# VectorE-only work of a round of eight steps put in other places of its queue

## The chip, the cores and the metric

The kernel runs on one core of one Trainium2 chip. The metric is device time in microseconds (us) for one launch; lower is better. Five engines work side by side, each through its own queue in order: PE (TensorE), DVE (VectorE), ACT (ScalarE), Pool (GpSimd) and SP, which issues DMAs. Semaphores, counted up by one engine and waited for by another, are the only order between queues.

## The reference, cut to what matters

One transformer block on x of 32 batches of 256 tokens by 128 channels, all in float32:

```
h = layernorm(x) * (1 + ca) + sa
q, k, v = h @ W_q, h @ W_k, h @ W_v            # 16 heads of 64
a = sigmoid(h @ W_gate + b_gate)
S = a_t * S + k_t (x) v_t ;  o_t = q_t . S     # a gated linear recurrence over the tokens
x = x + ga * (o @ W_o)
h = layernorm(x) * (1 + cb) + sb
probs = sigmoid(h @ router_w.T + routing_bias); the best 2 of 8 experts, scores normalised
x = x + gb * (shared expert(h) + sum over the two of score * expert(h))
```

sa, ca, ga, sb, cb and gb come from a small modulation of c, one row for each batch.

## The kernel before, in words

The first three quarters of the time are the attention. It runs in **16 rounds**; a round has two batches, a batch has four "duos" of head pairs, so a round has **eight steps**, s = 0 to 7, and step number d counts through all 128. Rounds 0, 1, 2 and 15 are written out, rounds 3 to 14 are a hardware loop. Every engine has a function `round_of_steps` which lists its work of the eight steps; the order in it is the order of the engine's queue. While round i does attention for its own batches, it also does the layer norm, the router and the choice of experts for the tokens of round i - 1 (from round 1 on the norm, "one"; from round 2 on the choice, "two"). After the attention come the shared expert and the blocks of routed tokens, which the change doesn't touch.

One step on each engine, with the lines by which the profile names them:

- **PE**: `attend(d-1)` (16 matmuls, L1638), `scores(d)` (L1623), the gate projection of step d+2 (L1535 to L1537 into z_bank), some small extra (the router's logits in step 0, a transpose in 1 and 5, `ranks` in 4, a transpose of the normed rows in 6 and 7), the q and k projection of step d+1 (L1535 to L1537 into qk_banks), `values` (L1578 to L1580) and `output` (L1649). The extras write to vo_bank, the PSUM bank that `values` writes next, so `values` waits until they are read: in step 4 for `s_pos`, which DVE raises when it has read the ranks.
- **DVE**: `first_head(d)` masks scores (L1196, L1198; waits for `scores(d)`), `products(d+1)` multiplies q and k by the gates (L1188, twice; waits for PE's projection), `scans(d+2)` makes the running products of gates (L1176, L1181; waits for Pool's `gates`). Between these stand the small pieces that the change moves: `logits` (L1115, reads the router's PSUM), `normalise` (L1020, xn for the next batch's attention), `split_h` (L1026, L1028), `moments` (L1009, L1013), `choose` (L1124 to L1134, best two experts), `weigh` (L1139 to L1148), `moments2` (L1093, L1097), `places` (L1156 to L1168: ranks from PSUM to row numbers; its second instruction, L1160, writes next_row and raises `s_pos`) and `normalise2` (L1109: four tiles of new_rows, two for each batch; each pair raises `s_xn2`).
- **ACT** copies PSUM and computes exponentials and tanh. `second_head` (L785, L786) copies the second head's scores to A.
- **Pool**: `mask_second_head(d)` (L510, twice; waits for ACT; PE's `attend(d)` waits for it), `growth` (L600) and `gates(d+2)` (L593, L595). Its extras: `logits_exp` in steps 1 and 2 (L576), `update_x` in 3 and 7 (L614, L617), `inverse_std` in 0 and 4, `scatter_rows` (L584, indirect DMAs, two in each of steps 5, 6, 7 and 0), and `h_rows` (L567 copy, L569 multiply, L571 add: scales and shifts the rows that `normalise2` made). `h_rows` for the first batch stands at the end of step 5, for the second at the start of step 6.

The few lines of Pool's `round_of_steps` on which its order in steps 5 and 6 rests (its waits are in the functions: `h_rows` for u waits for `s_xn2` of that u):

```
if s == 6 and one:
    h_rows((i - 1) * 2 + 1, i - 1, 1, i)
if s >= 5 and two:
    scatter_rows(i - 1, s_fill, (i - 1) * 16, ((0, 1), (2, 3), (4, 5))[s - 5])
mask_second_head(d)
...
if s == 5 and one:
    h_rows((i - 1) * 2, i - 1, 0, i)
```

Of the kernel before, what the change touches and what calls it, by code (L numbers as in the profile page):

```python
# [21 lines left out]
DUOS = PAIRS // 2  # L22
# [20 lines left out]
def block_kernel(nc, x, W_q, W_k, W_v, W_gate, b_gate, W_o, shared_gate, shared_up, shared_down,  # L43
# [11 lines left out]
    with ctx:  # L55
        def sb(name, shape, dt=f32):
            return ctx.enter_context(nc.sbuf_tensor(name, shape, dt))

        def sem(name):
            return ctx.enter_context(nc.semaphore(name))  # L60
# [24 lines left out]
        def ends(wide, chunk):  # L85
# [97 lines left out]
        dest = sb("dest", [P, TOP * PT], i32)  # L183
# [71 lines left out]
        s_r, s_lg, s_le, s_rt, s_pick, s_rk, s_pos, s_pl, s_dest = (sem(n) for n in (  # L255
            "router_psum", "logits_ready", "logits_exp", "routing_step", "experts_picked", "ranks_psum", "ranks_read",
            "place_step", "places_ready"))
# [730 lines left out]
        def _(dve):  # L988
# [10 lines left out]
            def alone(semaphore, count):  # L999


                count = count if isinstance(count, int) else dve.to_reg(count)
                dve.wait_ge(s_ident, 1)
                dve.wait_ge(semaphore, count)  # L1004
# [39 lines left out]
            for k in range(2):  # L1044
                ps = QK[1][:, k * B:(k + 1) * B]
                last = v.tensor_scalar(mod[:, k, :], ps, float(k % 2), None, ALU.add)
# [39 lines left out]
            def moments2(b, u, k):  # L1086
                alone(s_xu, b + 2)
                moments_again(b, u, k)
# [12 lines left out]
            def normalise2(b, u, k):  # L1101
                if u == 0:
                    if not (isinstance(k, int) and k == 1):
                        alone(s_yc, k * 16 - 16)
                    alone(s_rs2, k)
                for n in range(CHUNKS):
                    m = u * CHUNKS + n
                    rows = xs[:, ds(b * CHUNKS + n, 1), :].rearrange("p a d -> p (a d)")
                    ins = v.tensor_scalar(new_rows[:, m, 0:D], rows, mv2[:, m, 0:1], rstd2[:, m:m + 1],  # L1109
                                          ALU.subtract, ALU.mult)  # L1110
                ins.then_inc(s_xn2, 1)

            def logits(k, read=LG):
                alone(s_r, k)
                v.tensor_tensor(lg[:, :, :], read.rearrange("p (n e) -> p n e", n=PT),  # L1115
                                rbias[:, :].rearrange("p (a e) -> p a e", a=1).broadcast_to([P, PT, E]), ALU.add).then_inc(s_lg, 1)

            def chosen(k, count):
                alone(s_rt, (k - 1) * 6 + count)

            def choose(k):

                alone(s_le, k * PT)
                v.tensor_scalar(lg_1[:, :, :], lg_e[:, :, :], 1.0, 1.0, ALU.mult, ALU.add).then_inc(s_rt, 1)  # L1124
                chosen(k, 1)
                v.reciprocal(pr[:, :, :], lg_1[:, :, :]).then_inc(s_rt, 1)
                chosen(k, 2)
                for n in range(PT):
                    ins = v.max(top[:, n, :], pr[:, n, :])
                ins.then_inc(s_rt, 1)  # L1130
                chosen(k, 3)
                for n in range(PT):
                    v.max_index(top_i[:, n, :], top[:, n, :], pr[:, n, :])
                v.tensor_tensor(tsum[:, :], top[:, :, 0], top[:, :, 1], ALU.add).then_inc(s_rt, 1)  # L1134
# [12 lines left out]
                chosen(k, 6)  # L1147
                v.tensor_tensor(picked[:, :, :], pick[:, 0, :, :], pick[:, 1, :, :], ALU.add).then_inc(s_pick, 1)  # L1148

            def places(k, where=dest):  # L1150

                def step(count):
                    alone(s_pl, (k - 1) * 3 + count)

                alone(s_rk, k)
                v.tensor_tensor(place_e[:, :, :], RANK[:, 0:PT * E].rearrange("p (n e) -> p n e", n=PT),  # L1156
                                next_row[:, :].rearrange("p (a e) -> p a e", a=1).broadcast_to([P, PT, E]),
                                ALU.add).then_inc(s_pl, 1)
                step(1)
                v.tensor_tensor(next_row[:, :], next_row[:, :], RANK[:, PT * E:(PT + 1) * E], ALU.add).then_inc(s_pos, 1)  # L1160
                for t in range(TOP):
                    ins = v.tensor_tensor(place_k[:, t, :, :], pick[:, t, :, :], place_e[:, :, :], ALU.mult)
                ins.then_inc(s_pl, 1)
                step(2)
                v.tensor_reduce(place_f[:, :, :], place_k[:, :, :, :], AX.X, ALU.add).then_inc(s_pl, 1)
                step(3)
                alone(s_e0, k)
                v.tensor_copy(where[:, :], place_f[:, :, :].rearrange("p t n -> p (t n)")).then_inc(s_dest, 1)  # L1168

            def scans(d):  # L1170

                alone(s_a, d + 1)
                if not (isinstance(d, int) and d == 0):
                    alone(s_gm, d)
                    alone(s_kt, d)
                v.tensor_tensor_scan(G[:, 0:WIDE - 1], gi_t[:, 0:WIDE - 1], cap[:, 0:WIDE - 1], 1.0, ALU.mult, ALU.min)  # L1176
                alone(s_at, d + 1)
                if not (isinstance(d, int) and d == 0):
                    alone(s_kx, d)
                    alone(s_qt, d)  # L1180
                v.tensor_tensor_scan(F[:, 0:WIDE - 1], ga_t[:, 0:WIDE - 1], restart[:, 0:WIDE - 1], 1.0, ALU.mult, ALU.add).then_inc(s_fg, 1)  # L1181

            def products(d):

                alone(s_fg, d + 1)
                alone(s_qk, d + 1)
                for out, off, wide, signal in ((kt, T, G, s_kt), (qt, 0, F, s_qt)):
                    v.tensor_tensor(out[:, :, :].rearrange("p u (c t) -> p u c t", c=CHUNKS),  # L1188
                                    QKS[:, :, off:off + T].rearrange("p u (c t) -> p u c t", c=CHUNKS),
                                    wide.rearrange("p (u c x) -> p u c x", u=2, c=CHUNKS)[:, :, :, 0:P], ALU.mult).then_inc(signal, 1)  # L1190

            def first_head(d):
                alone(s_sx, d + 1)
                blocks = A[:, 0, :, :, :].rearrange("p u c t -> p (u c t)")
                mask = causal[:, :, :].bitcast(i32).rearrange("p c t -> p (c t)")
                v.copy_predicated(blocks[:, 0:4 * P], mask[:, 0:4 * P], S[:, 0:4 * P])  # L1196
                alone(s_ax, d * 2 + 1)
                v.copy_predicated(blocks[:, 4 * P:6 * P], mask[:, P:3 * P], S[:, 4 * P:6 * P]).then_inc(s_am, 1)  # L1198

            def round_of_steps(i, last):  # L1200
                one = not (isinstance(i, int) and i < 1)
                two = not (isinstance(i, int) and i < 2)
                for s in range(2 * DUOS):
                    half, e = s // DUOS, s % DUOS
                    b, d = i * 2 + half, i * 2 * DUOS + s
                    more = not (last and half == 1)
                    first_head(d)
                    if s == 3 and two:
                        choose(i - 1)
                    if s == 5 and one:  # L1210
                        for u in range(2):
                            normalise2((i - 1) * 2 + u, u, i)
                    if e == 0 and more:
                        normalise(b * CHUNKS + CHUNKS, s_rs, b + 2, s_xn)
                    if s == 0 and two:
                        logits(i - 1)
                    if e == 1 and more:
                        split_h((1 - half) * T, b + 2)
                    if s == 4 and two:
                        places(i - 1)  # L1220
                    if not (last and s == 2 * DUOS - 1):
                        products(d + 1)
                    if s == 3 and two:
                        weigh(i - 2, i - 1)
                    if s == 3 and one:
                        moments2(b - 1, 1, i)
                    if s == 7:
                        moments2(b - 1, 0, i + 1)
                    if e == (3 if isinstance(b, int) and b == 0 else 2) and not last:
                        if isinstance(b, int) and b == 0:  # L1230
                            dve.wait_ge(s_x_rest, 16)
                        moments(b * CHUNKS + 2 * CHUNKS, b + 3)
                    if s == 3 and not one:
                        split_shared_expert()
                    if not (last and s >= 2 * DUOS - 2):
                        scans(d + 2)
# [101 lines left out]
            with growing(dve):  # L1338
# [47 lines left out]
                with dve.Fori(0, ROUNDS) as r:  # L1386
                    k = r + 1 + AGAIN
# [548 lines left out]
```

## Time and profile before

| | |
|---|---|
| three timed runs | 1336.66 us median (1334.47 to 1336.96) |
| the profiled execution | 1335.02 us; its span, first to last instruction, 1332.9 us |
| PE | busy 91% of the span |
| DVE, Pool, ACT | busy 78%, 71%, 54% |
| mean granted PE clock | 0.979 of full speed |

Busy shares are means over a program of unlike stages. Times inside a run are counted from the span's start; the rounds of the loop lie between about 200 and 940 us and repeat each 61.6 us. The rows below are from round 8 (about 509.6 to 571.2 us) where nothing else is said.

### The profile page before, as it was taken

Reading aid. Unit: us, or ns where it says so; the run is one execution under the profiler, and the core shown is the slowest. Engines: PE = TensorE matmul, PEld = TensorE weight load, DVE = VectorE, ACT = ScalarE, POOL = GpSimd, SP = SyncE. Lnnn points to the kernel's source line nnn. Section 1 sums busy time; section 2 is a strip of 40 time slices with the busy share of each in tenths; the row PEclk is TensorE's granted clock in tenths of the full one; section 3 lists DMA queues with packets and bytes.
Section 4 is the critical chain, followed back from the end, with each engine's and each line's share of the span. In section 5 each row is a group of like instructions: output and inputs, shape, how many; then the busy total and the mean of one; then the engine's idle time right before and its main releaser. Section 6 shows DMA issues by size and latency. Waiting matters only on the chain. (4 is left out here: it accounts for less than half of the span.)

```text
span 1332.9 us, 35442 instructions
## 1 busy us (share of the span) xinstructions
PE 1209.7 (91%) x10935; PEld 1063.2 (80%) x10935; DVE 1039.1 (78%) x2183; ACT 717.1 (54%) x1637; POOL 946.5 (71%) x1288
## 2 busy tenths in 40 slices
PE   5999999999999999998999999999989799999960
PEld 5888878888888878787888888887878688898850
DVE  7778788787878788888878787878766478887767
ACT  4666656556555556555555655655645345445420
POOL 4336687768696968778786969686876457777754
PEclk9999999999999999999999999999999999999995
DMA  8810202021120202020202112020202266666146
GB/s 247 240 69 2 90 22 87 25 85 58 47 98 7 101 8 97 10 95 20 85 24 85 63 42 101 4 101 8 99 26 92 70 189 193 191 178 182 61 155 224
DMA packets 88445, 119.30 MB, mean 90 GB/s; under 512 B 9652, under 2 KB 52327, under 8 KB 88384
## 3 DMA queue, kind: packets, MB, share of 16 engines
q1 hardware_dynamic: 79296, 101.47, 23.7%
q0 software_dynamic: 9088, 17.07, 3.7%
q8 instruction: 31, 0.51, 0.2%
q14 instruction: 30, 0.25, 0.1%
HBM read 50.29 MB, written 61.79 MB: 84 GB/s over the span
## 5 line engine op out<-in xcount | busy, mean ns | idle before, releaser
L1188 DVE TENSOR_TENSOR pairs<-qk_banks,pairs 128x512 f32<-128x512 f32 x256 | 164.5, 684 | 82.0 <-PE qk_banks L1537 81.5
L1638 PE MATMUL vo_bank<-A,shared 128*64 128x256 f32 (+1 forms) x2048 | 197.0, 335 | 27.5 <-POOL A L510 26.7
L710 POOL DMA_INDIRECT y_dram<-pairs,y_row x156 | 158.2, 1014 | 68.2 <-issue 43.9
L1176 DVE TENSOR_TENSOR_SCAN pairs<-pairs,shared 128x515 f32<-128x515 f32 x128 | 174.2, 1361 | 36.3 <-POOL pairs L593 30.1
L510 POOL TENSOR_SCALAR_AFFINE_SELECT A<-A 128x256 f32<-128x256 f32 x256 | 100.0, 416 | 136.3 <-ACT A L786 136.1
L1623 PE MATMUL score_banks<-pairs 64*128 64x128 f32 x2048 | 193.1, 286 | 3.2 <-ACT kx L779 3.2
L1638 PEld LDWEIGHTS vo_bank<-A,shared 128*64 128x64 f32 x2048 | 129.3, 138 | 81.7 <-issue 24.0
L1181 DVE TENSOR_TENSOR_SCAN pairs<-pairs,shared 128x515 f32<-128x515 f32 x128 | 167.8, 1311 | 0.0
L1623 PEld LDWEIGHTS score_banks<-pairs 64*128 64x128 f32 x2048 | 147.0, 189 | 25.7 <-issue 25.7
L584 POOL DMA_INDIRECT rows_dram<-token_rows,dest x120 | 124.9, 1041 | 58.3 <-issue 31.5
L767 ACT ACTIVATE shared<-vo_bank 128x512 f32<-128x512 f32 x128 | 76.5, 598 | 165.0 <-PE vo_bank L1638 165.0
L1535 PE MATMUL qk_banks<-h_hi,big 128*128 128x256 f32 x512 | 151.8, 297 | 0.0
L1537 PE MATMUL qk_banks<-h_hi,big 128*128 128x256 f32 x512 | 144.3, 282 | 0.0
L1649 PEld LDWEIGHTS y_bank<-wo,shared 128*128 128x128 f32 x1024 | 133.8, 191 | 13.1 <-ACT h_tile L792 1.1
L1536 PE MATMUL qk_banks<-h_lo,big 128*128 128x256 f32 x512 | 144.1, 281 | 0.0
L1649 PE MATMUL y_bank<-wo,shared 128*128 128x128 f32 x1024 | 135.1, 275 | 1.6 <-ACT h_tile L792 0.9
L758 ACT ACTIVATE shared<-vo_bank 128x512 f32<-128x512 f32 x128 | 76.5, 598 | 104.5 <-PE vo_bank L1580 104.5
L576 POOL TENSOR_TENSOR lg_e<-inv_e,lg 128x8 f32<-128x8 f32 x64 | 119.2, 1876 | 9.3 <-DVE lg L1115 9.3
L1196 DVE COPY_PREDICATED A<-causal,score_banks 128x512 f32<-128x512 int32 x128 | 93.7, 732 | 29.1 <-PE score_banks L1623 26.7
L746 ACT ACTIVATE pairs<-z_bank,neg_bg 128x256 f32<-128x256 f32 x256 | 107.6, 473 | 6.6 <-PE z_bank L1537 2.9
L785 ACT ACTIVATE A<-score_banks 128x256 f32<-128x256 f32 x128 | 49.2, 385 | 114.4 <-PE score_banks L1623 114.4
L752 ACT ACTIVATE pairs<-z_bank,half_bg 128x256 f32<-128x256 f32 x256 | 108.4, 486 | 0.0
(252 smaller groups left out, 3163.9 us busy)
## 6 DMA issues: line engine op xcount, KB each, us to landing
rows_dram<-pad_row SPq DMA_DIRECT2D x17, 2112.0 KB, 8.1
ga_all<-rows_dram SPq DMA_DIRECT2D x39, 264.0 KB
pairs<-y_dram SPq DMA_DIRECT2D x16, 512.0 KB
pairs<-in_L_ffn_gate_w_dram SPq DMA_DIRECT2D x39, 128.0 KB
pairs<-in_L_ffn_up_w_dram SPq DMA_DIRECT2D x39, 128.0 KB
ga_all<-in_L_ffn_down_w_dram SPq DMA_DIRECT2D x39, 128.0 KB, 2.2
mod_rows<-mod_rows_dram SPq DMA_DIRECT2D x32, 128.0 KB, 3.1
h_all<-h_tile SPq DMA_DIRECT2D x16, 256.0 KB, 2.3
```

The costliest lines, as they stand in the source:

```text
L576: g.tensor_tensor(lg_e[:, n, :], inv_e[:, n, :], lg[:, n, :], ALU.pow).then_inc(s_le, 1)
L584: g.indirect_dma_start(rows_dram, bass.IndirectOffsetOnAxis(ap=places[:, m:m + 1], axis=0), rows[:, m % PT, :], None, bounds_check=ROWS - ...
L710: g.indirect_dma_start(y_dram, bass.IndirectOffsetOnAxis(ap=y_row[:, u, n:n + 1], axis=0), y_out[:, u, n, :], None, bounds_check=TOKENS * ...
L1176: v.tensor_tensor_scan(G[:, 0:WIDE - 1], gi_t[:, 0:WIDE - 1], cap[:, 0:WIDE - 1], 1.0, ALU.mult, ALU.min)
L1181: v.tensor_tensor_scan(F[:, 0:WIDE - 1], ga_t[:, 0:WIDE - 1], restart[:, 0:WIDE - 1], 1.0, ALU.mult, ALU.add).then_inc(s_fg, 1)
L1188: v.tensor_tensor(out[:, :, :].rearrange("p u (c t) -> p u c t", c=CHUNKS), QKS[:, :, off:off + T].rearrange("p u (c t) -> p u c t", c=CHU ...
L1535: t.matmul(dst, hi, m_hi, start=True, stop=False)
L1536: t.matmul(dst, hi, m_lo, start=False, stop=False)
L1537: return t.matmul(dst, lo, m_hi, start=False, stop=True)
L1623: last = t.matmul(S[:, first:first + P], keys[rows, :], queries[rows, :], start=True, stop=True)
L1638: last = t.matmul(VO[h * DK:(h + 1) * DK, u * T + k * P:(u + 1) * T], v_sb[:, k, vcols], blocks.rearrange("p c t -> p (c t)"), start=(k == ...
L1649: last = t.matmul(Y[:, k * D:(k + 1) * D], oT[:, u * T + k * P:u * T + (k + 1) * P], wo[:, 2 * e + u, :], start=(e == 0 and u == 0 and k = ...
```

## The change: what it does

In DVE's `round_of_steps` the small pieces stand in other places; no piece is added, removed or made different, and no other engine's order changes.

- `logits` (step 0) stands directly behind `first_head`, `normalise` (steps 0 and 4) behind `products`, not ahead of it.
- `split_h` (steps 1 and 5) stands behind `products`.
- `moments` of the second batch of a round's pair goes from step 2 to step 1 in the first half; in the second half it stays in step 6.
- `choose` goes from step 3, ahead of `products`, to step 2, behind `products`.
- `places` is cut in two: `rank_rows`, the two instructions that read PSUM, stands directly behind `first_head` in step 4; `destinations`, the rest, behind `products`.
- `normalise2`: its four instructions stood in step 5; now those of the first batch stand in step 5 and those of the second batch in step 6, both ahead of `products`.

```diff
-            def places(k, where=dest):
-
-                def step(count):
-                    alone(s_pl, (k - 1) * 3 + count)
+            def rank_rows(k):
 
                 alone(s_rk, k)
                 v.tensor_tensor(place_e[:, :, :], RANK[:, 0:PT * E].rearrange("p (n e) -> p n e", n=PT),
                                 next_row[:, :].rearrange("p (a e) -> p a e", a=1).broadcast_to([P, PT, E]),
                                 ALU.add).then_inc(s_pl, 1)
-                step(1)
+                alone(s_pl, (k - 1) * 3 + 1)
                 v.tensor_tensor(next_row[:, :], next_row[:, :], RANK[:, PT * E:(PT + 1) * E], ALU.add).then_inc(s_pos, 1)
+
+            def destinations(k, where=dest):
...
+            def places(k, where=dest):
+                rank_rows(k)
+                destinations(k, where)
...
                     first_head(d)
-                    if s == 3 and two:
-                        choose(i - 1)
-                    if s == 5 and one:
-                        for u in range(2):
-                            normalise2((i - 1) * 2 + u, u, i)
+                    if s == 0 and two:
+                        logits(i - 1)
+                    if s == 4 and two:
+                        rank_rows(i - 1)
+                    if s in (5, 6) and one:
+                        normalise2((i - 1) * 2 + s - 5, s - 5, i)
+                    if not (last and s == 2 * DUOS - 1):
+                        products(d + 1)
+                    if s == 4 and two:
+                        destinations(i - 1)
                     if e == 0 and more:
                         normalise(b * CHUNKS + CHUNKS, s_rs, b + 2, s_xn)
-                    if s == 0 and two:
-                        logits(i - 1)
                     if e == 1 and more:
                         split_h((1 - half) * T, b + 2)
-                    if s == 4 and two:
-                        places(i - 1)
-                    if not (last and s == 2 * DUOS - 1):
-                        products(d + 1)
+                    if s == 2 and two:
+                        choose(i - 1)
                     if s == 3 and two:
                         weigh(i - 2, i - 1)
...
-                    if e == (3 if isinstance(b, int) and b == 0 else 2) and not last:
+                    if s == (6 if half else 3 if isinstance(b, int) and b == 0 else 1) and not last:
```

DVE's queue in step 4 of round 2 (written out, so that no loop registers stand between), from `first_head` to `scans`, before:

```order
L1196 COPY_PREDICATED A<-causal,score_banks 128x512
L1198 COPY_PREDICATED A<-causal,score_banks 128x256
L1020 TENSOR_SCALAR xn<-xs,mv,rstd 128x128 x2
L1156 TENSOR_TENSOR place_e<-vo_bank,next_row 128x32
L1160 TENSOR_TENSOR next_row<-next_row,vo_bank 128x8
L1162 TENSOR_TENSOR place_k<-pick,place_e 128x32 x2
L1165 TENSOR_REDUCE place_f<-place_k 128x8
L1168 CAST dest<-place_f 128x8
L1188 TENSOR_TENSOR pairs<-qk_banks,pairs 128x512 x2
L1176 SCALAR_TENSOR_TENSOR pairs<-pairs,shared 128x515
L1181 SCALAR_TENSOR_TENSOR pairs<-pairs,shared 128x515
```

The same place of the same engine after the change, whose lines have other numbers:

```order
L1203 COPY_PREDICATED A<-causal,score_banks 128x512
L1205 COPY_PREDICATED A<-causal,score_banks 128x256
L1153 TENSOR_TENSOR place_e<-vo_bank,next_row 128x32
L1157 TENSOR_TENSOR next_row<-next_row,vo_bank 128x8
L1195 TENSOR_TENSOR pairs<-qk_banks,pairs 128x512 x2
L1165 TENSOR_TENSOR place_k<-pick,place_e 128x32 x2
L1168 TENSOR_REDUCE place_f<-place_k 128x8
L1171 CAST dest<-place_f 128x8
L1020 TENSOR_SCALAR xn<-xs,mv,rstd 128x128 x2
L1183 SCALAR_TENSOR_TENSOR pairs<-pairs,shared 128x515
L1188 SCALAR_TENSOR_TENSOR pairs<-pairs,shared 128x515
```

The instruction that writes next_row moved ahead of xn and ahead of `products`; xn and the making of dest moved behind `products`.

DVE's queue from step 5 (`first_head`) to `products` of step 6, the same round, before:

```order
L1196 COPY_PREDICATED A<-causal,score_banks 128x512
L1198 COPY_PREDICATED A<-causal,score_banks 128x256
L1109 TENSOR_SCALAR new_rows<-xs,mv2,rstd2 128x128 x4
L1026 CAST h_hi<-h_full 128x256
L1028 TENSOR_TENSOR h_lo<-h_full,h_hi 128x256
L1188 TENSOR_TENSOR pairs<-qk_banks,pairs 128x512 x2
L1176 SCALAR_TENSOR_TENSOR pairs<-pairs,shared 128x515
L1181 SCALAR_TENSOR_TENSOR pairs<-pairs,shared 128x515
L1196 COPY_PREDICATED A<-causal,score_banks 128x512
L1198 COPY_PREDICATED A<-causal,score_banks 128x256
L1188 TENSOR_TENSOR pairs<-qk_banks,pairs 128x512 x2
```

And there after the change:

```order
L1203 COPY_PREDICATED A<-causal,score_banks 128x512
L1205 COPY_PREDICATED A<-causal,score_banks 128x256
L1109 TENSOR_SCALAR new_rows<-xs,mv2,rstd2 128x128 x2
L1195 TENSOR_TENSOR pairs<-qk_banks,pairs 128x512 x2
L1026 CAST h_hi<-h_full 128x256
L1028 TENSOR_TENSOR h_lo<-h_full,h_hi 128x256
L1183 SCALAR_TENSOR_TENSOR pairs<-pairs,shared 128x515
L1188 SCALAR_TENSOR_TENSOR pairs<-pairs,shared 128x515
L1203 COPY_PREDICATED A<-causal,score_banks 128x512
L1205 COPY_PREDICATED A<-causal,score_banks 128x256
L1109 TENSOR_SCALAR new_rows<-xs,mv2,rstd2 128x128 x2
L1195 TENSOR_TENSOR pairs<-qk_banks,pairs 128x512 x2
```

Two of the four new_rows instructions moved from step 5 to step 6, behind `first_head` of step 6; h_hi and h_lo moved behind `products`.

Pool's queue from `mask_second_head` of step 5 to that of step 6 reads alike before and after:

```order
L510 AFFINE_SELECT A<-A 128x2x128 x2
L600 TENSOR_TENSOR xn<-pairs 128x2
L593 TENSOR_SCALAR pairs<-pairs 128x4x128
L595 TENSOR_SCALAR pairs<-pairs 128x4x128
L567 COPY new_rows<-token_ids 128x2
L569 TENSOR_TENSOR new_rows<-new_rows,mod_rows 128x2x128
L571 TENSOR_TENSOR new_rows<-new_rows,mod_rows 128x2x128
L567 COPY new_rows<-token_ids 128x2
L569 TENSOR_TENSOR new_rows<-new_rows,mod_rows 128x2x128
L571 TENSOR_TENSOR new_rows<-new_rows,mod_rows 128x2x128
L584 DMA rows_dram<-token_rows,dest 73216x132 x2
L510 AFFINE_SELECT A<-A 128x2x128 x2
```

Nothing moved here: the second three of new_rows (second batch) stand ahead of the two DMAs and of the mask of step 6.

## Rows read from the trace of the kernel before

**Rows 1.** Waits of the whole run: total us, times, longest us.

```profile
PE vo_bank L1638 <- POOL A L510: 26.7, 27, 2.4
...
PE vo_bank L1578 <- DVE next_row L1160: 25.0, 14, 2.2
```

**Rows 2.** Timeline of PE: start, us, line, tile, count, idle before and its releaser.

```profile
533.39 0.28 PE L1537 MATMUL qk_banks<-h_hi,big 128*128 128x256 f32 x1
...
542.81 0.50 PE L1578 MATMUL vo_bank<-big,h_hi 128*128 128x512 f32 x1 [1.94 <-DVE next_row L1160]
...
546.04 0.49 PE L1623 MATMUL score_banks<-pairs 64*128 64x128 f32 x4
...
560.17 1.52 PE L1638 MATMUL vo_bank<-A,shared 128*64 128x256 f32 x16 [1.25 <-POOL A L510]
```

**Rows 3.** Timeline of PE, step 4 of round 5 and step 6 of round 15.

```profile
356.47 0.50 PE L1578 MATMUL vo_bank<-big,h_hi 128*128 128x512 f32 x1 [1.93 <-DVE next_row L1160]
...
361.21 0.57 PE L1623 MATMUL score_banks<-pairs 64*128 64x128 f32 x4
...
989.13 2.54 PE L1638 MATMUL vo_bank<-A,shared 128*64 128x256 f32 x16 [2.37 <-POOL A L510]
```

**Rows 4.** Timeline of DVE, steps 0 to 4 of round 8.

```profile
510.56 0.58 DVE L1020 TENSOR_SCALAR xn<-xs,mv,rstd 128x128 f32 x2
...
519.56 0.52 DVE L1026 CAST h_hi<-h_full 128x256 fp32r<-128x256 f32 x1 [1.09 <-ACT h_full L763]
...
526.90 1.29 DVE L1188 TENSOR_TENSOR pairs<-qk_banks,pairs 128x512 f32<-128x512 f32 x2 [1.28 <-PE qk_banks L1537]
...
529.08 1.34 DVE L1176 TENSOR_TENSOR_SCAN pairs<-pairs,shared 128x515 f32<-128x515 f32 x1
...
532.42 0.41 DVE L1124 TENSOR_SCALAR lg<-lg_e 128x32 f32<-128x32 f32 x1
...
534.56 1.28 DVE L1188 TENSOR_TENSOR pairs<-qk_banks,pairs 128x512 f32<-128x512 f32 x2
...
540.21 0.72 DVE L1196 COPY_PREDICATED A<-causal,score_banks 128x512 f32<-128x512 int32 x1
...
541.14 1.25 DVE L1020 TENSOR_SCALAR xn<-xs,mv,rstd 128x128 f32 x2
542.31 0.18 DVE L1156 TENSOR_TENSOR place_e<-vo_bank,next_row 128x32 f32<-128x32 f32 x1
542.59 0.16 DVE L1160 TENSOR_TENSOR next_row<-next_row,vo_bank 128x8 f32<-128x8 f32 x1
```

**Rows 5.** Timeline of DVE, steps 5 and 6 of round 8.

```profile
548.73 1.64 DVE L1109 TENSOR_SCALAR new_rows<-xs,mv,rstd 128x128 f32 x4
550.28 0.28 DVE L1026 CAST h_hi<-h_full 128x256 fp32r<-128x256 f32 x1
...
550.94 1.28 DVE L1188 TENSOR_TENSOR pairs<-qk_banks,pairs 128x512 f32<-128x512 f32 x2
...
553.34 1.69 DVE L1181 TENSOR_TENSOR_SCAN pairs<-pairs,shared 128x515 f32<-128x515 f32 x1
554.96 0.72 DVE L1196 COPY_PREDICATED A<-causal,score_banks 128x512 f32<-128x512 int32 x1
```

**Rows 6.** Timeline of Pool, steps 5 and 6 of round 8.

```profile
551.45 0.18 POOL L567 COPY new_rows<-token_ids 128x2 f32 x1
...
552.48 1.47 POOL L571 TENSOR_TENSOR new_rows<-new_rows,mod_rows 128x256 f32<-128x256 f32 x1
553.89 1.12 POOL L567 COPY new_rows<-token_ids 128x2 f32 x1
...
555.86 0.74 POOL L571 TENSOR_TENSOR new_rows<-new_rows,mod_rows 128x256 f32<-128x256 f32 x1
...
559.16 0.77 POOL L510 TENSOR_SCALAR_AFFINE_SELECT A<-A 128x256 f32<-128x256 f32 x2
```

**Rows 7.** One window: PE, PEld, DVE, ACT, POOL busy, granted PE clock, DMA.

```profile
358.00:361.40 3.40, 3.40 (x21) 2.09 (x22) 2.78 (x3) 0.72 (x4) 2.06 (x2) 0.50 0.12 40
```

More of the change, by code:

```diff
@@ L1158, in places, with step @@
                                 ALU.add).then_inc(s_pl, 1)
-                step(1)
+                alone(s_pl, (k - 1) * 3 + 1)
                 v.tensor_tensor(next_row[:, :], next_row[:, :], RANK[:, PT * E:(PT + 1) * E], ALU.add).then_inc(s_pos, 1)
+            def destinations(k, where=dest):
+                def step(count):
+                    alone(s_pl, (k - 1) * 3 + count)
                 for t in range(TOP):
```

## The prediction

> **What bounds the kernel now.** I read the list of waits first, then the timeline of one loop round engine by engine, and in it only the places where PE stands still. PE is the busiest engine, and in the attention its steps follow each other without a gap, so what can be won or lost there is PE's idle time. Two kinds of wait recur in every round [rows 1]: `values` of step 4 waits for DVE's next_row (14 times, 25.0 us) and `attend` waits for Pool's mask (27 times, 26.7 us). In round 8 the first is 1.94 us, ahead of the matmul at 542.81, and the second is 1.25 us in step 6, ahead of 560.17 [rows 2]. Rounds 2 to 14 give 13 waits like the latter and round 15 one of 2.37 [rows 3]; what is left of the 26.7 is 8.1 for 13 waits in step 7, 0.62 each. The reader should see that DVE is late in step 4 and Pool in steps 6 and 7: two causes, and the change has a hand in both.
>
> **Step 4, what is taken away.** In step 4 DVE masks at 540.21, makes xn from 541.14, and only then reads the ranks, at 542.31 and 542.59; PE starts 0.22 us after the last of these [rows 2, 4]. Without the wait PE would have started at 542.81 - 1.94 = 540.87. Two things bring next_row forward. With xn behind `products`, 542.31 - 541.14 = 1.17 us go. And `choose` has left step 3: it took 534.56 - 532.42 = 2.14 us between `first_head` and `products`. `products` can now begin when PE's last projection matmul ends, at 533.39 + 0.28 = 533.67, say 533.8, which is 0.76 before 534.56; `first_head` of step 4 follows 0.76 earlier. next_row then starts at 542.59 - 1.17 - 0.76 = 540.66, PE at 540.88: the wait is gone. What hides `choose` now? It and the moments go into steps 1 and 2, where DVE had idled 1.09 and 1.28 us [rows 4]. `products` with moments took 529.08 - 526.90 = 2.18 us in step 2; `products` (1.29) with `choose` (2.14) take 3.43, so step 3's `first_head` comes about 1.25 late and ends near 532.42 + 1.25 = 533.67, just when PE is ready. If that cover fails, only the 1.17 stays. Gain per round: from 1.17 to 1.94, plus at most 0.2 for PE's slow first matmul after a wait (0.50 us at 542.81). I take 1.85.
>
> **Step 6, what is added.** Here the edit moves work onto Pool's path. `normalise2` for the second batch stood in step 5 and was done before 550.28; Pool's second `h_rows` started at 553.89, when Pool itself was free, and did not wait for DVE [rows 5, 6]. Now it stands behind `first_head` of step 6, and that behind PE's scores of step 6. Pool's queue is in order: behind the waiting `h_rows` stand its multiply and add, two indirect DMAs of `scatter_rows`, and the mask of step 6, for which PE's `attend` waits already. Step by step:
>
> `first_head` of step 6 starts at 554.96 [rows 5]; the next DVE instruction follows 541.14 - 540.21 = 0.93 later [rows 4], 555.9. The two new_rows instructions take 0.58, as the like pair at 510.56 [rows 4], or up to half of 1.64 [rows 5]; done at 556.5 to 556.7. Pool answers in 0.2 (as PE did above): `h_rows` from about 556.8. Alone it takes 552.48 - 551.45 + 0.74 = 1.77 [rows 6], and it meets there only `products`, which read PSUM; it ends at about 558.5. Before, it ended at 555.86 + 0.74 = 556.60, and the mask began 2.56 later, at 559.16; these 2.56 (two DMAs and their gaps) don't change. So the mask comes some 1.9 later. The rows of before hold a longer case: as contended as it was, the second half took 556.60 - 553.89 = 2.71, which makes the mask 2.8 late.
>
> The Trainium skill (SBUF — State Buffer, "SBUF: two separate sides") says that a VectorE instruction with two SBUF inputs and a GpSimd instruction take one shared port pair in turns, the later blocked until the other is done. The trace agrees: the copy that takes 0.18 alone took 1.12 and ended at 555.01, with DVE's scan, at 555.03 [rows 5, 6]. By that rule the moved `h_rows`, which meets no scan, keeps its 1.77, and the mask is 1.9 late, not 2.8.
>
> There is a second delay. `split_h` took 550.94 - 550.28 = 0.66 ahead of `products`, in time that PE's projection partly covered; behind `products` it stands ahead of the scans, and Pool's first `h_rows` (from 551.45) is just then at work, so `split_h` and the scans can lose up to another 0.7 or so to it (one add of 0.74). What `normalise2` frees in step 5, about 0.8, pays for most of it. I put 0.4 on the mask: 2.3 late, from 1.9 to 2.8. The wait in step 6 becomes 1.25 + 2.3 = 3.55 us. Step 7's wait (0.62) keeps its size, since Pool paces from mask to mask there and its work is the same.
>
> **PE's clock.** A longer wait has a price of its own. In round 5, directly behind the wait of 1.93, the granted clock was 0.50 from 358.0 to 361.4 [rows 7], that is 1.2 of 2.4 GHz; from `values` to the next `scores` took 361.21 - 356.47 = 4.74 us where round 8 took 546.04 - 542.81 = 3.23 [rows 2, 3]: 1.5 us lost. Of the twelve loop rounds with a wait of about 1.94 only this one fell; none of the 1.25 did; the one of 2.37 in round 15 did (its 16 matmuls took 2.54 us, not 1.52 [rows 2, 3]). A wait of 3.55 should fall in most rounds. Of the 1.5 us, 0.62 disappear in step 7's wait for Pool, which doesn't get longer. I charge 0.9 per round, from 0 to 1.5.
>
> The Trainium skill (TensorE: Matmul & The Clock Gate, "HAM oscillation — how this bites in real kernels") describes loops whose bursts of matmuls are parted by waits and that fall to half clock in each turn. At the present waits the trace shows it in one turn of twelve; by that page the longer wait would pay it in every turn.
>
> **The rest costs nothing that I can see.** `logits` reads PSUM as early as before. xn in step 0 now ends behind `products`, a few tenths before the scans; the next user is PE's transpose in step 1, and DVE's 1.09 of idle in step 1 takes the lateness [rows 4]; without that cover, 0.5 per round. `split_h` is needed by PE a step later. dest comes a few tenths earlier in time, and Pool is idle then. No DMA moves except those behind the mask's queue, above. The tail keeps its order.
>
> **The sum**, against the profiled execution of 1335.0: a loop round -1.85 + 2.3 + 0.9 = +1.35, twelve of them +16.2. Round 1 has the `h_rows` but no DMAs, so only about +0.5; round 2 about like the loop, +1.6; round 15 waits already 2.37 for the mask and is at half clock, +0.6. Round 5's fall behind step 4 goes, -1.5. Together +17.4: 1352.4. The median of the timed runs is 1.6 above the profiled execution, so 1354.
>
> **Rivals.**
> 1. *The wait comes, the clock holds.* For it: eleven of twelve waits of 1.94 did not fall. Against: that of 2.37 did. Then a loop round gives +0.45, in all 5.4 + 0.5 + 0.7 + 0.6 - 1.5 = +5.7: 1342; with the mask only 1.9 late, 1337.
> 2. *Faster.* Step 6 costs less than step 4 gives. The place is the mask of step 6; the point from which it decides is a mask late by less than step 4's gain, with no fall of the clock. With 1.9 late and the full 2.14 (wait and slow first matmul): -0.24 by twelve, -1.5 for round 5, +1 for rounds 1, 2 and 15: -3.4, 1333. For it: Pool loses the contended copy. Against: that is in the 1.9 already, and it needs the clock to hold.
> 3. *It doesn't do what it says.* Steps 1 and 2 don't hold the moved work, next_row stays late, the gain is 1.17 or less: 0.68 by twelve on top, about +8: 1362. For it: in my count step 3's `first_head` ends in the very hundredth in which PE is ready.
> 4. *Pool's lateness is spent elsewhere*, for example when the clock costs its whole 1.5 and the mask is 2.8 late: +2.45 by twelve and 2 more: near 1368.
>
> **How the numbers follow.** Forecast (1346 to 1360) 0.53, rival 1 (1335 to 1346, the lower end likelier since the mask's 1.9 is worked out and the rest estimated) 0.20, rival 2 0.09, rival 3 0.11, rival 4 0.07. A change of 0.2%, 2.7 us, is about what can be told from none here: below 1334.0 is rival 2, 0.09; between 1334.0 and 1339.3 two thirds of rival 1, 0.13; above, 0.78. The range leaves out rivals 2 and 4: 1336 to 1365; the forecast's own is 1346 to 1360.
>
> **What would show it.** Right: the wait of `values` for next_row under 0.3 us in every round; a new wait of Pool's new_rows copy for DVE's new_rows in step 6, some 2.5 to 3 us; `attend` of step 6 waiting 3 to 4 us for the mask; half clock behind it in most rounds; rounds of about 63.0 us, not 61.6. Wrong: Pool's copy not waiting, or rounds of 61.6 or less. What would make it wrong above all: a mask that comes on time because scores of step 6 or `first_head` come earlier than I have them.

## The result and the profile after

The change makes the kernel slower: 1359.43 us median of four timed runs (1359.02 to 1365.22), against 1336.81 (1334.47 to 1340.32) for the kernel before; the ratio is 1.0179 [1.0152, 1.0206]. The forecast was 1354, its own range 1346 to 1360.

| | before | after |
|---|---|---|
| the profiled execution | 1335.02 us | 1365.22 us |
| its span | 1332.9 us | 1363.1 us |
| mean granted PE clock | 0.979 | 0.952 |
| DVE, Pool, ACT busy | 78%, 71%, 54% | 75%, 66%, 52% |

The profiled execution is the longest of the four; the other three have spans of 1357.0 to 1357.5 and a mean clock of 0.959 to 0.960. DVE, Pool and ACT work a little less than before; PE has as many matmuls as before, and they are busy for 1237.7 us, not 1209.7. The page of after, span and busy time:

```profile
span 1363.1 us, 35442 instructions
PE 1237.7 (91%) x10935; PEld 1084.2 (80%) x10935; DVE 1024.3 (75%) x2183; ACT 711.1 (52%) x1637; POOL 900.6 (66%) x1288
```

The list of waits of after (engine, tile and line that waits, what for: us in total, times, longest); `attend` is L1646 now, `values` L1586, `normalise2` still L1109:

```profile
POOL new_rows L567 <- DVE new_rows L1109: 63.4, 16, 4.3
PE vo_bank L1646 <- POOL A L510: 54.3, 15, 4.5
...
PE vo_bank L1586 <- DVE next_row L1157: 0.3, 1, 0.3
```

Held against [rows 1], the two waits of PE went opposite ways: the 25.0 us for next_row are gone, the 26.7 for Pool's mask are 54.3, and now 15 waits in place of 27. One wait is new, and before has none of it: Pool for DVE's new_rows, once in each of rounds 1 to 15 and once behind them.

To see where in a round the time lies, I take the stretch from the first `scores` of one step to the first of the next on PE's timeline. A typical loop round, in us, with e4, an experiment below, beside it:

```
step            0→1   1→2   2→3   3→4   4→5   5→6    6→7   7→0    round
before          7.80  7.14  6.91  6.91  9.41  7.14   8.44  7.83   61.6
after           7.80  7.14  6.91  6.91  7.50  7.14  12.25  7.31, 8.21 or 8.65  62.98, 63.87 or 64.30
after with e4   7.80  7.14  6.91  6.91  7.50  7.14  10.82  7.96   62.2
```

Everything happens in two places. Step 4 is 1.91 shorter. Step 6 is 3.81 longer, and what follows it takes three values in turn, in a pattern of three rounds; the mean round of after is 63.74 over the twelve. By stages the profiled execution is 30.2 longer: 24.1 in the loop's twelve rounds (764.9 for 740.8), 2.2 up to the loop, 1.8 in round 15, 2.1 behind the attention. No kernel edits the code of that last stage, which took 341.3 to 349.8 us over all the profiles of this study. But what Pool and PE's clock carry over from round 15 reaches into it (in e7 the last `attend` waits 3.74 us there), so whether its 2.1 come from the change stays open.

**Step 4.** DVE's timeline of after in round 8 (start, us, line, operation, [idle before]), then PE's:

```profile
551.61 0.72 DVE L1203 COPY_PREDICATED A<-causal,score_banks 128x512 f32<-128x512 int32 x1
...
552.55 0.18 DVE L1153 TENSOR_TENSOR place_e<-vo_bank,next_row 128x32 f32<-128x32 f32 x1
552.83 0.16 DVE L1157 TENSOR_TENSOR next_row<-next_row,vo_bank 128x8 f32<-128x8 f32 x1
```

```profile
553.05 0.50 PE L1586 MATMUL vo_bank<-big,h_hi 128*128 128x512 f32 x1
```

Between mask and ranks no xn stands any more, as it did in [rows 4], and `values` has no idle time before it, where [rows 2] showed 1.94.

**Step 6.** Pool's timeline of after in round 8, from its mask of step 5 to that of step 6, and PE's `attend` and `scores`:

```profile
559.16 0.79 POOL L510 TENSOR_SCALAR_AFFINE_SELECT A<-A 128x256 f32<-128x256 f32 x2
...
562.61 0.73 POOL L571 TENSOR_TENSOR new_rows<-new_rows,mod_rows 128x256 f32<-128x256 f32 x1
567.59 0.19 POOL L567 COPY new_rows<-token_ids 128x2 f32 x1 [4.26 <-DVE new_rows L1109]
567.73 0.74 POOL L569 TENSOR_TENSOR new_rows<-new_rows,mod_rows 128x256 f32<-128x256 f32 x1
568.61 0.73 POOL L571 TENSOR_TENSOR new_rows<-new_rows,mod_rows 128x256 f32<-128x256 f32 x1
...
571.92 0.77 POOL L510 TENSOR_SCALAR_AFFINE_SELECT A<-A 128x256 f32<-128x256 f32 x2
```

```profile
572.93 2.83 PE L1646 MATMUL vo_bank<-A,shared 128*64 128x256 f32 x16 [3.75 <-POOL A L510]
575.69 0.67 PE L1631 MATMUL score_banks<-pairs 64*128 64x128 f32 x4
```

The chain is to be read upwards. `attend` stands 3.75 us for the mask; the mask stands in Pool's queue behind two indirect DMAs, and these behind an `h_rows` whose copy stood 4.26 us for rows that DVE writes only after its `first_head` of step 6:

```profile
565.80 0.72 DVE L1203 COPY_PREDICATED A<-causal,score_banks 128x512 f32<-128x512 int32 x1
...
566.74 0.60 DVE L1109 TENSOR_SCALAR new_rows<-xs,mv,rstd 128x128 f32 x2
```

From mask to mask Pool takes 571.92 - 559.16 = 12.76 us, where before the same two starts (548.71 and 559.16) lay 10.45 apart [rows 6]. And the 16 matmuls behind the wait take 2.83, not 1.52. The windows of after (from:to, us, busy time of PE, PEld, DVE, ACT and Pool, then granted clock) behind step 6's wait, in round 8 and in round 10:

```profile
572.70:576.10 3.40, 3.17 (x20) 2.09 (x22) 2.57 (x2) 0.30 (x1) 3.20 (x5) 0.50 0.00 0
576.10:579.50 3.40, 3.40 (x41) 3.28 (x40) 1.73 (x3) 2.25 (x7) 2.94 (x3) 1.00 0.06 20
699.00:702.40 3.40, 2.63 (x16) 1.70 (x16) 2.04 (x2) 0.00 (x0) 3.40 (x6) 0.50 0.06 20
702.40:705.80 3.40, 3.40 (x28) 3.05 (x27) 1.41 (x2) 0.89 (x3) 2.74 (x4) 0.50 0.00 0
705.80:709.20 3.40, 3.40 (x28) 3.27 (x28) 1.71 (x4) 2.68 (x8) 2.93 (x6) 1.00 0.16 56
```

0.50 is 1.2 of 2.4 GHz. Behind the 14 waits of 3.7 us and more (rounds 2 to 15) the 16 matmuls take 2.83 as here, in round 2 alone 2.68; behind the one of 1.04, in round 1, they take 1.52. In round 10 it lasts through a second stretch: that is why 7→0 takes 8.21 or 8.65 in two rounds of three.

### The profile page after: what moved, and what is told of

It reads as the page before. It is cut to its first block and busy times, and to the rows that moved or that the text cites. A ratio compares the mean times of both kernels' runs of the same rounds, so it can differ in the third digit from the quotient of the medians.

```text
span 1363.1 us, 35442 instructions
## 1 busy us (share of the span) xinstructions
PE 1237.7 (91%) x10935; PEld 1084.2 (80%) x10935; DVE 1024.3 (75%) x2183; ACT 711.1 (52%) x1637; POOL 900.6 (66%) x1288
## 5 line engine op out<-in xcount | busy, mean ns | idle before, releaser
L1646 PE MATMUL vo_bank<-A,shared 128*64 128x256 f32 (+1 forms) x2048 | 212.8, 354 | 55.1 <-POOL A L510 54.3
L1646 PEld LDWEIGHTS vo_bank<-A,shared 128*64 128x64 f32 x2048 | 137.4, 146 | 114.1 <-issue 67.6
L1183 DVE TENSOR_TENSOR_SCAN pairs<-pairs,shared 128x515 f32<-128x515 f32 x128 | 163.1, 1274 | 57.9 <-POOL pairs L593 49.9
L1631 PE MATMUL score_banks<-pairs 64*128 64x128 f32 x2048 | 200.7, 296 | 3.2 <-ACT kx L779 3.2
L584 POOL DMA_INDIRECT rows_dram<-token_rows,dest x120 | 138.3, 1152 | 66.2 <-issue 33.6
L1631 PEld LDWEIGHTS score_banks<-pairs 64*128 64x128 f32 x2048 | 154.3, 198 | 27.6 <-issue 27.6
L1188 DVE TENSOR_TENSOR_SCAN pairs<-pairs,shared 128x515 f32<-128x515 f32 x128 | 161.7, 1263 | 0.0
L576 POOL TENSOR_TENSOR lg_e<-inv_e,lg 128x8 f32<-128x8 f32 x64 | 106.3, 1675 | 10.4 <-DVE lg L1115 10.4
```

The source lines that it names most:

```text
L584: g.indirect_dma_start(rows_dram, bass.IndirectOffsetOnAxis(ap=places[:, m:m + 1], axis=0), rows[:, m % PT, :], None, bounds_check=ROWS - ...
L1631: last = t.matmul(S[:, first:first + P], keys[rows, :], queries[rows, :], start=True, stop=True)
L1646: last = t.matmul(VO[h * DK:(h + 1) * DK, u * T + k * P:(u + 1) * T], v_sb[:, k, vcols], blocks.rearrange("p c t -> p (c t)"), start=(k == ...
```

## The experiments

The theory: DVE's second pair of `normalise2` comes too late for Pool, whose queue holds the mask of step 6 behind it; PE's wait for that mask then costs clock too. Step 4's edits are a gain. Rivals were another part of the change as the cause (the first three runs), a wait alone without the clock (e4), and Pool's own time as what counts, not what it waits for (the last three).

### e1: normalise2 goes back, all else as after

```diff
-                    if s in (5, 6) and one:
-                        normalise2((i - 1) * 2 + s - 5, s - 5, i)
+                    if s == 5 and one:
+                        for u in range(2):
+                            normalise2((i - 1) * 2 + u, u, i)
```

> The kernel after, with all four instructions of normalise2 back in step 5; everything else as changed. Theory (Pool's second h_rows waits in step 6 for DVE, the other moves gain): Pool's new_rows copy doesn't wait for DVE, attend of step 6 waits about 1.25 us as before, next_row's wait stays away, rounds of 59.7 us, time 1310 (1306 to 1318), faster than both. Rival (the other moves cost: moments and choose crowd steps 1 and 2, split_h behind the products makes the scans of step 5 late): the time stays above 1337.

Measured: 1303.09 us (1300.41 to 1307.79), 0.9763 [0.9738, 0.9788] of before. The whole loss hangs on those two instructions, and the rest of the change is worth 33 us, more than was expected. Eight of the twelve loop rounds are 58.6: 4→5 is 7.50 as in after, but 6→7 is 7.35 where before had 8.44. Pool's timeline of e1 in round 8:

```profile
530.81 0.78 POOL L510 TENSOR_SCALAR_AFFINE_SELECT A<-A 128x256 f32<-128x256 f32 x2
...
534.91 0.26 POOL L567 COPY new_rows<-token_ids 128x2 f32 x1
535.12 0.73 POOL L569 TENSOR_TENSOR new_rows<-new_rows,mod_rows 128x256 f32<-128x256 f32 x1
535.99 0.73 POOL L571 TENSOR_TENSOR new_rows<-new_rows,mod_rows 128x256 f32<-128x256 f32 x1
...
539.93 0.79 POOL L510 TENSOR_SCALAR_AFFINE_SELECT A<-A 128x256 f32<-128x256 f32 x2
```

Mask to mask is 9.12, not 10.45. The copy that took 1.12 before, when it met a scan [rows 6], takes 0.26. With `split_h` behind `products`, DVE's first scan starts only at 536.05, and it is the scan that now takes 1.75 while Pool ends its `h_rows`. DVE's first scan of e1 in that step:

```profile
536.05 1.75 DVE L1183 TENSOR_TENSOR_SCAN pairs<-pairs,shared 128x515 f32<-128x515 f32 x1
```

The wait of step 6 is 0.16, where 1.25 was expected to stay; that of step 7 is still 0.64. In rounds 3, 9 and 11 the wait of step 6 is 1.22 to 1.36 after all (rows of round 9 under e6).

### e2: only the second pair of normalise2 is moved, all else as before

The edit is the reverse of e1's, made in the kernel before.

> The kernel before, with only the second pair of normalise2 moved to step 6 ahead of the products. Theory: the one edit brings the whole loss: attend of step 6 waits 3.5 us or more and half clock follows in most rounds, while next_row's wait stays; 3.6 us a round more, 1375 to 1387. Rival (the other moves cost): within 5 us of 1337.

Measured: 1384.16 us (1381.44 to 1385.12), 1.0352 [1.0332, 1.0371]. The waits of e2 hold both losses side by side, step 6's new one and step 4's old one:

```profile
PE vo_bank L1637 <- POOL A L510: 45.7, 15, 4.5
POOL new_rows L567 <- DVE new_rows L1109: 45.3, 16, 3.0
...
PE vo_bank L1577 <- DVE next_row L1160: 25.0, 14, 2.1
```

With e1 this settles which part costs: moved alone it costs 47.8 us, taken out of the change it gives back 56.3. The wait of step 6 is 3.0 to 3.2 us in the loop, a little less than the 3.5 expected, with half clock behind each. Step 4's wait, as long as before, now falls to half clock too in four loop rounds of twelve (4→5 of 10.96 in rounds 5, 8, 11 and 14), where before has one. Of the 50.0 us by which the profiled execution is longer than that of before, 6.8 lie behind the attention, so the 47.8 is not all paid in the rounds.

### e3: step 4's part without choose

In the kernel before, `places` is cut as in the change and `normalise` goes behind `products`; `choose` stays in step 3.

```diff
-                    if e == 0 and more:
-                        normalise(b * CHUNKS + CHUNKS, s_rs, b + 2, s_xn)
...
-                        places(i - 1)
+                        rank_rows(i - 1)
...
+                    if s == 4 and two:
+                        destinations(i - 1)
+                    if e == 0 and more:
+                        normalise(b * CHUNKS + CHUNKS, s_rs, b + 2, s_xn)
```

> The kernel before, with places cut in two (its reads of PSUM ahead of the products, the rest behind) and xn of steps 0 and 4 behind the products; choose stays in step 3, moments in step 2, normalise2 in step 5. Prediction's step on next_row: only 1.17 of the 1.94 us go, so next_row's wait is about 0.8 us and the time 1319 (1314 to 1324). Rival (choose's move out of step 3 isn't needed): next_row's wait under 0.3 us and 1310, like the run with normalise2 back.

Measured: 1325.83 us (1324.91 to 1327.58), 0.9926 [0.9909, 0.9943]. PE's timeline of e3 in round 8:

```profile
536.39 0.50 PE L1587 MATMUL vo_bank<-big,h_hi 128*128 128x512 f32 x1 [0.79 <-DVE next_row L1157]
```

0.79 of the wait is left, and 4→5 is 8.25, 1.16 below 9.41: the 1.17 of the prediction. The time is 2 us above the expected range, since 5→6 and 6→7 are 0.19 and 0.37 longer than before (7.33 and 8.81). For 6→7 the trace shows where: mask to mask is 10.90, not 10.45, because Pool's second `h_rows` meets DVE's scans with its copy and its multiply (1.13 and 1.72; before 1.12 and 0.74). What makes 5→6 longer is not shown.

### e4: PE kept at work during the wait

After, with 14 matmuls of 512 columns ahead of `attend` of step 6, in the wait. They write to vo_bank, which `values` has left, and nothing reads what they make.

```diff
-            def attend(d, e, values_copied):
+            def attend(d, e, values_copied, filler=0):
+                if filler:
+                    pe.wait_ge(s_v, values_copied)
+                    for _ in range(filler):
+                        t.matmul(VO, w_hi[:, 2, 0:P], w_hi[:, 3, 0:512], start=True, stop=True)
```

> The kernel after, with 14 matmuls of 512 columns whose result nobody reads (about 3.2 us at full clock) put on PE ahead of attend of step 6 from round 2 on, in the time in which it waits for the mask. Theory (half clock behind the wait has a price of its own, 1.1 to 1.8 us a round): no half clock behind step 6, time 1337 to 1347. Rival (Pool's mask paces the round, the clock is hidden behind it): 1355 or more, as after.

Measured: 1346.63 us (1342.98 to 1348.15), 1.0068 [1.0048, 1.0089]: work without use makes the kernel 12.8 us faster than after. PE's timeline of e4 (`attend` of steps 6 and 7 is L1650), and its windows around the first:

```profile
560.17 3.49 PE L1640 MATMUL vo_bank<-big 128*128 128x512 f32 x14
564.00 1.52 PE L1650 MATMUL vo_bank<-A,shared 128*64 128x256 f32 x16 [0.34 <-issue]
...
571.96 1.52 PE L1650 MATMUL vo_bank<-A,shared 128*64 128x256 f32 x16 [0.76 <-POOL A L510]
```

```profile
560.50:564.00 3.50, 3.16 (x15) 2.29 (x13) 0.35 (x3) 0.20 (x1) 2.93 (x6) 1.00 0.12 39
564.00:567.50 3.50, 3.50 (x44) 3.04 (x45) 2.77 (x2) 0.99 (x3) 3.30 (x5) 1.00 0.00 0
```

The mask comes as late as in after (Pool's copy waits 4.26 here too), but `attend` takes 1.52 and the clock stays at 1.00. Step 7's wait is there, 0.76, where after has none. So e4 parts the two prices: the mask alone makes 6→7 10.82 - 8.44 = 2.38 longer, and the clock costs 63.74 - 62.20 = 1.54 a round in the profiled execution.

### e5: e1 with Pool's scatters of rows behind the gates

e1 left waits for Pool's mask, so here the indirect DMAs of steps 6 and 7 go behind `gates` of their step, and those of step 0 behind `gates` of step 2.

```diff
-                    if s == 0 and three:
-                        scatter_rows(i - 2, s_fill, (i - 2) * 16, (6, 7))
...
-                    if s >= 5 and two:
-                        scatter_rows(i - 1, s_fill, (i - 1) * 16, ((0, 1), (2, 3), (4, 5))[s - 5])
+                    if s == 5 and two:
+                        scatter_rows(i - 1, s_fill, (i - 1) * 16, (0, 1))
...
+                    if s >= 6 and two:
+                        scatter_rows(i - 1, s_fill, (i - 1) * 16, ((2, 3), (4, 5))[s - 6])
+                    if s == 2 and three:
+                        scatter_rows(i - 2, s_fill, (i - 2) * 16, (6, 7))
```

> The kernel after with normalise2 back in step 5, and with Pool's order changed: the indirect DMAs of steps 6 and 7 stand behind gates of their step, those of step 0 behind gates of step 2. Theory (Pool's queue order in front of the masks is what is left to win): the waits for the mask in step 6 (0.2 to 1.4 us) and step 7 (0.65) go, rounds of about 57.7 us, time 1290 (1284 to 1297). Rival (Pool's amount of work paces these steps, whatever the order): the wait moves to a later mask, 1300 or more, as with normalise2 back.

Measured: 1286.03 us (1285.39 to 1286.38), 0.9613 [0.9596, 0.9629], the best of all. No wait of PE for the mask is left in its list, and a round is 57.9 (steps 6 and 7 take 7.13 each). Step 4 is 0.20 longer than in e1 (7.70): `values` waits for next_row again, some 0.2 us. On PE's timeline of e5, `attend` of steps 6 and 7 has no idle time before it:

```profile
534.29 1.52 PE L1649 MATMUL vo_bank<-A,shared 128*64 128x256 f32 x16
...
541.43 1.52 PE L1649 MATMUL vo_bank<-A,shared 128*64 128x256 f32 x16
```

### e6: the second pair late in step 5

After, with the second pair in step 5, but behind `products` and `split_h`.

```diff
-                    if s in (5, 6) and one:
-                        normalise2((i - 1) * 2 + s - 5, s - 5, i)
+                    if s == 5 and one:
+                        normalise2((i - 1) * 2, 0, i)
...
+                    if s == 5 and one:
+                        normalise2((i - 1) * 2 + 1, 1, i)
```

> The kernel after, with the second pair of normalise2 in step 5 behind the products and split_h, where step 6 had it ahead of the products. Theory (what counts is only that Pool finds the rows when it is free): no wait of Pool for DVE, time 1303 (1297 to 1310), like the run with all four in front. Rival (the pair delays the scans and the masking of step 6 by its 0.6 us and so the mask): 1308 to 1316.

Measured: 1335.52 us (1332.94 to 1340.42, ten runs), 0.9984 [0.9967, 1.0]. Both expectations missed: this is 32 us above e1. Pool's timeline of e6, then PE's:

```profile
546.69 0.78 POOL L510 TENSOR_SCALAR_AFFINE_SELECT A<-A 128x256 f32<-128x256 f32 x2
...
551.91 0.86 POOL L567 COPY new_rows<-token_ids 128x2 f32 x1 [1.06 <-DVE new_rows L1109]
552.72 1.73 POOL L569 TENSOR_TENSOR new_rows<-new_rows,mod_rows 128x256 f32<-128x256 f32 x1
...
557.90 0.79 POOL L510 TENSOR_SCALAR_AFFINE_SELECT A<-A 128x256 f32<-128x256 f32 x2
```

```profile
558.92 2.83 PE L1648 MATMUL vo_bank<-A,shared 128*64 128x256 f32 x16 [2.22 <-POOL A L510]
```

The copy waits 1.06, and that puts it and the multiply beside DVE's two scans (551.57 to 553.91): 0.86 and 1.73, for 0.26 and 0.73 in e1. Mask to mask is 11.21, so rows that come 1.06 late bring the mask 2.09 later than in e1. The wait of 1.06, 0.60 more for the copy and 1.00 more for the multiply make up 2.66 of delay; the first DMA behind them takes 0.64 less (1.04, for 1.68 in e1), which leaves 2.02 of the 2.09. The wait is 2.22, and half clock follows, here and in ten of the twelve loop rounds; in rounds 3 and 11 the clock holds behind the same wait. The Trainium skill (SBUF — State Buffer, "SBUF: two separate sides") has the two engines take the port pair in turns, each for a whole instruction; the rows agree, and by e1 and e6 which engine loses the time is set by which comes first.

e1 holds both cases in one kernel. In its round 9 the first scan starts at 593.89, ahead of Pool's multiply, and now Pool loses the time:

```profile
593.89 1.22 DVE L1183 TENSOR_TENSOR_SCAN pairs<-pairs,shared 128x515 f32<-128x515 f32 x1
```

```profile
593.62 0.39 POOL L567 COPY new_rows<-token_ids 128x2 f32 x1
593.97 1.67 POOL L569 TENSOR_TENSOR new_rows<-new_rows,mod_rows 128x256 f32<-128x256 f32 x1
595.77 1.47 POOL L571 TENSOR_TENSOR new_rows<-new_rows,mod_rows 128x256 f32<-128x256 f32 x1
...
599.73 0.79 POOL L510 TENSOR_SCALAR_AFFINE_SELECT A<-A 128x256 f32<-128x256 f32 x2
```

Mask to mask is 599.73 - 589.38 = 10.35 there, for 9.12 in round 8, and 6→7 is 8.55, though Pool waits for no rows of DVE there.

### e7: Pool's mask of step 6 ahead of the late rows

After, with Pool's second `h_rows` and the two DMAs of step 6 behind mask, `growth` and `gates`; `normalise2` stays where the change puts it.

```diff
-                    if s == 6 and one:
-                        h_rows((i - 1) * 2 + 1, i - 1, 1, i)
-                    if s >= 5 and two:
-                        scatter_rows(i - 1, s_fill, (i - 1) * 16, ((0, 1), (2, 3), (4, 5))[s - 5])
+                    if s in (5, 7) and two:
+                        scatter_rows(i - 1, s_fill, (i - 1) * 16, (0, 1) if s == 5 else (4, 5))
...
+                    if s == 6 and one:
+                        h_rows((i - 1) * 2 + 1, i - 1, 1, i)
+                    if s == 6 and two:
+                        scatter_rows(i - 1, s_fill, (i - 1) * 16, (2, 3))
```

> The kernel after with DVE's order untouched, the second pair of normalise2 in step 6, but on Pool the second h_rows and the two DMAs of step 6 behind mask, growth and gates of step 6. Theory (the loss is the mask queued behind the waiting h_rows, not the late rows): no wait of attend of step 6 beyond 0.5 us, no half clock, time 1300 (1292 to 1312). Rival (Pool has no room: the late h_rows makes the masks of steps 7 and 0 late instead): 1330 or more.

Measured: 1337.07 us (1334.14 to 1338.82, ten runs), 0.9994 [0.9984, 1.0004]. The theory, that the order in the queue is all, fell. Pool's timeline of e7, then PE's:

```profile
552.28 0.77 POOL L510 TENSOR_SCALAR_AFFINE_SELECT A<-A 128x256 f32<-128x256 f32 x2 [2.74 <-ACT A L788]
...
563.98 0.78 POOL L510 TENSOR_SCALAR_AFFINE_SELECT A<-A 128x256 f32<-128x256 f32 x2
```

```profile
564.99 2.83 PE L1648 MATMUL vo_bank<-A,shared 128*64 128x256 f32 x16 [2.47 <-POOL A L510]
```

The mask of step 6 is in time (6→7 is 7.14), but Pool stands idle for 2.74 ahead of it, with the rows still to do behind it. That time is missing at the next mask: 11.70 later, and `attend` of step 7 waits 2.47 and falls to half clock, as it does in ten of the twelve loop rounds; in rounds 5 and 10 the clock holds. The loop's rounds are 61.50 on average, 2.57 above e1's 58.93, so the loss has only moved. In these runs Pool has no time to stand still over steps 5 to 7, wherever in its queue it does so: between the masks of steps 5 and 7 e7 keeps four indirect DMAs, and e5 has two.

## Why the prediction came out as it did

**Step 4, what is taken away** was right: 1.85 predicted, 9.41 - 7.50 = 1.91 measured. The 1.17 for xn is shown by e3 (1.16). What is left, 8.25 - 7.50 = 0.75, is what `choose` was to bring (0.76); that difference lies between e3 and after, which differ in more than `choose`, so it agrees, but is not shown alone. Rival 3 is excluded by the list of waits.

**Step 6, what is added** was right in mechanism and size: 2.3 predicted for the mask, 2.38 in e4; 3.55 for `attend`, 3.75 in after. The parts agree too. The moved `h_rows` takes 569.34 - 567.59 = 1.75 from copy to the end of the add, as the 1.77 alone, not the contended 2.71 of [rows 6], and the DMAs behind it keep their 2.58 (569.34 to 571.92, for 2.56). `split_h` behind `products` is longer beside Pool's first `h_rows`, as the second delay had it: its cast takes 0.72, for 0.28 in [rows 5]. A sign was off: Pool's own wait is 4.26, not 2.5 to 3. Its first `h_rows` no longer meets a scan (the add takes 0.73, for 1.47 in [rows 6]), so Pool comes to the copy earlier and stands longer, which moves no mask. Step 7's wait kept its size while the clock held, 0.76 in e4 for 0.62.

**PE's clock** is the term that was mis-sized in the profiled execution: 0.9 a round was charged, 1.54 measured. The 0.9 was one fall, 1.5 from [rows 2, 3], less the 0.62 that step 7's wait gives back. In a round of 62.98 it went just so: 12.25 - 10.82 = 1.43 lost in 6→7, 7.96 - 7.31 = 0.65 given back in 7→0, together 0.78. But in the two other rounds of three the half clock lasts on into the next stretch, nothing is given back, and the price is 1.68 and 2.12 (by 7→0 of 8.21 and 8.65). Nor does the clock fall in "most" rounds: it falls behind every one of the waits. The Trainium skill (TensorE: Matmul & The Clock Gate, "HAM oscillation — how this bites in real kernels") describes such a fall in each turn of a loop whose bursts are parted by waits; the trace agrees, with the matmuls at half clock in 14 rounds of 14. Rival 1, a clock that holds, was e4 and not after. In the other three executions, some 6 us shorter at a higher mean clock, the charge would be 1.54 - 6/12 = 1.0 if the 6 us lie in the loop; and the medians of after and e4 lie 12.8 apart, 0.91 for each of the 14 rounds that have the extra matmuls. Both are estimates, since none of those executions is shown here by a trace. By them the 0.9 was about right for the timed runs, and that is in part luck: it was read from one fall, and the pattern of three rounds was not foreseen.

**The sum.** A loop round was to be +1.35 and is 63.74 - 61.6 = +2.14. The 0.79 between them are the clock (0.64), 7→0 (0.13) and the mask (0.08), less 0.06 that step 4 gave more. Round 15 was put at +0.6 and is +1.8; rounds 1 and 2 are +0.9 and +1.9, for 0.5 and 1.6. So the forecast of 1354 was low by 5, within its range; which term the 5 belong to in the timed runs is not shown. The profiled execution, where the table above is from, was to be 17.4 longer and is 30.2 longer. Of these 12.8 the loop has 24.1 - 14.7 = 9.4, round 15 has 1.2, the stretch ahead of the loop 0.1, and the stage behind the attention, which was put at nothing, 2.1.

## What to carry to other kernels

An instruction moved later on an engine with time to spare is free only if the engine that reads its result isn't itself due: look at the reader's queue, and at what stands behind the reader in it. Here a move of 0.6 us of DVE work cost 56 us, since Pool, at 66 to 71% busy, had no slack in just those three steps; putting Pool's queue in another order only moved the wait (e7), while taking work out of those steps removed it (e5). Price a wait of PE with the clock behind it, and where a wait can't be removed, work without use in it may be cheaper than the idle time (e4).

## What was not expected of the hardware

- DVE and Pool at work beside each other: being first decides. Pool's copy and two passes took 0.26, 0.73 and 0.73 when they were under way before DVE's scan, and the scan then took 1.75 instead of 1.22; begun 1.06 late they took 0.86, 1.73 and 0.74 (e1, e6). The 1.06 cost the mask 2.09, and the kernel 32 us, the clock behind the wait included. In round 9 of e1 a scan that started 0.08 us ahead of the multiply was enough to make the two passes 1.67 and 1.47.
- Half clock behind equal waits is not equally long. In after, 3.75 us of idle time were followed by 7→0 of 7.31, 8.21 and 8.65 in turn, again every third round. In e2 the same wait of about 1.94 in step 4 fell in every third round, in before in one of twelve. What sets this was not tried.
- Of shorter waits, those of about 2.22 (e6) and 2.47 (e7) fell to half clock in ten loop rounds of twelve each, those of 1.6 (e3) in none. Eleven of the twelve of about 1.94 before did not fall, and the one of 2.37 did [rows 3].
